# Full attention: the weighing of a head's values in one burst per head, a new instruction order on all engines, and a shorter pipeline

### Which function is being tuned?

```python
q, k, v = (split(q), split(k), split(v))
scores = jnp.einsum('bhqd,bhkd->bhqk', q, k) * scale
# second attention: scores = (q.k + q_stp.cross_kv) * temp
attn = jax.nn.softmax(scores, axis=-1)
ctx = jnp.einsum('bhqk,bhkd->bhqd', attn, v)
```

### What does the change do?

`weigh` handles all eight key tiles of a head in one burst, waits for all sixteen exponentials of the head, and signals `pv_done` after every key tile and not after every four. An `exponential` of the next head may overwrite a key tile as soon as that tile has been weighed. The step of TensorE is now: the burst of one head, then the sixteen `score_for_max` of another, with scores 2 to 15 of a third and 0 and 1 of a fourth between them. VectorE's `maximum` 13 to 15 of a head move to the start of its next step, ahead of `row_maxima`, `invert` and `finish`, which now stand together. ScalarE does all sixteen exponentials of a head in one step. A head passes TensorE in three steps after its first and not in four.

```diff
-    MISC_JOBS = [("row", 1), ("turn", 4)]
+    MISC_JOBS = [("row", 1), ("turn", 3)]
...
-                wait(pool, pv_done, 2 * (it - RING) + 2)
+                wait(pool, pv_done, QT * (it - RING) + QT)
...
-            def weigh(h, grp):
+            def weigh(h):
                 it, r, turn = h
-                pe.wait_ge(exp_done, UNITS * it + 8 * grp + 8)
-                if grp == 0:
-                    pe.wait_ge(v_taken, it + 1)
-                    wait(pe, o_taken, it)
-                for kt in range(4 * grp, 4 * grp + 4):
+                pe.wait_ge(exp_done, UNITS * it + UNITS)
+                pe.wait_ge(v_taken, it + 1)
+                wait(pe, o_taken, it)
+                for kt in range(QT):
                     for j in range(QUARTERS):
                         mm = pe.matmul(O[VW * j:VW * (j + 1), :], vh[:, r, kt, :], probs[:, kt, j * QW:(j + 1) * QW],
                                        start=(kt == 0), stop=(kt == QT - 1))
-                mm.then_inc(pv_done, 1)
+                    mm.then_inc(pv_done, 1)
...
 (exponential)
-                if k % 8 == 0:
-                    wait(act, pv_done, 2 * (it - 1) + k // 8 + 1)
+                if k % 2 == 0:
+                    wait(act, pv_done, QT * (it - 1) + k // 2 + 1)
```

More of the change, by code:

```diff
@@ L885, in step @@
             def step(t, u, turn):
-                h0, h1, h2, h3, h4 = (stage(t, u, turn, lag) for lag in (0, 1, 2, 3, 4))
+                h0, h1, h2, h3 = (stage(t, u, turn, lag) for lag in (0, 1, 2, 3))
                 if h3:
[L888 to L919, removed]
+                    weigh(h3)
                 if h0:
                     score_for_max(h0, 0)
-                if h3:
-                    score(h3, 13)
+                if h2:
+                    score(h2, 2)
                 if h0:
                     score_for_max(h0, 1)
-                if h3:
-                    score(h3, 14)
+                if h2:
+                    score(h2, 3)
+                if h1:
+                    max_row(h1)
                 if h0:
                     score_for_max(h0, 2)
-                if h3:
-                    score(h3, 15)
+                if h2:
+                    score(h2, 4)
                 if h0:
@@ L934, in step @@
                 if h2:
[L935 to L939, removed]
+                    score(h2, 5)
                 if h0:
@@ L942, in step @@
                 if h2:
-                    score(h2, 2)
+                    score(h2, 6)
                 if h0:
@@ L946, in step @@
                 if h2:
-                    score(h2, 3)
+                    score(h2, 7)
+                if h2:
+                    score(h2, 8)
                 if h0:
@@ L950, in step @@
                 if h2:
-                    score(h2, 4)
-                if h4:
-                    turn_output(h4)
+                    score(h2, 9)
                 if h0:
                     score_for_max(h0, 7)
-            over_heads(pe, step, 4, beside.get("pe", {}))
+                if h2:
+                    score(h2, 10)
+                if h0:
+                    score_for_max(h0, 8)
+                if h2:
+                    score(h2, 11)
+                if h2:
+                    score(h2, 12)
+                if h0:
+                    score_for_max(h0, 9)
+                if h2:
+                    score(h2, 13)
+                if h0:
+                    score_for_max(h0, 10)
+                if h2:
+                    score(h2, 14)
+                if h0:
+                    score_for_max(h0, 11)
+                if h2:
+                    score(h2, 15)
+                if h0:
+                    score_for_max(h0, 12)
+                if h1:
+                    score(h1, 0)
+                if h0:
+                    score_for_max(h0, 13)
+                if h1:
+                    score(h1, 1)
+                if h0:
+                    score_for_max(h0, 14)
+                if h3:
+                    turn_output(h3)
+                if h0:
+                    score_for_max(h0, 15)
+            over_heads(pe, step, 3, beside.get("pe", {}))
         @block.scalar
@@ L968, in take_output @@
                 it, r, turn = h
-                act.wait_ge(pv_done, 2 * it + 2)
+                act.wait_ge(pv_done, QT * it + QT)
                 wait(act, turned, it - 1)
@@ L975, in exponential @@
                 act.wait_ge(st_done, UNITS * it + k + 1)
-                if k % 8 == 0:
-                    wait(act, pv_done, 2 * (it - 1) + k // 8 + 1)
+                if k % 2 == 0:
+                    wait(act, pv_done, QT * (it - 1) + k // 2 + 1)
                 act.activation(probs[:, k // 2, (k % 2) * CH:(k % 2 + 1) * CH], ST(r, k), ACT.Exp).then_inc(exp_done, 1)
             def step(t, u, turn):
-                h0, h1, h2 = (stage(t, u, turn, lag) for lag in (0, 1, 2))
+                h1, h2, h3 = (stage(t, u, turn, lag) for lag in (1, 2, 3))
+                if h2:
+                    exponential(h2, 0)
+                if h2:
+                    exponential(h2, 1)
+                if h3:
+                    take_output(h3)
+                if h2:
+                    exponential(h2, 2)
+                if h2:
+                    exponential(h2, 3)
+                if h1:
+                    take_row(h1)
+                if h2:
+                    exponential(h2, 4)
+                if h2:
+                    exponential(h2, 5)
                 if h2:
                     exponential(h2, 6)
+                if h2:
                     exponential(h2, 7)
+                if h2:
                     exponential(h2, 8)
+                if h2:
                     exponential(h2, 9)
+                if h2:
                     exponential(h2, 10)
+                if h2:
                     exponential(h2, 11)
+                if h2:
                     exponential(h2, 12)
+                if h2:
                     exponential(h2, 13)
+                if h2:
                     exponential(h2, 14)
+                if h2:
                     exponential(h2, 15)
[L993 to L1005, removed]
+            over_heads(act, step, 3, beside.get("act", {}))
         @block.vector
@@ L1039, in step @@
                 if h1:
-                    row_maxima(h1)
[L1041 to L1047, removed]
+                    maximum(h1, 13)
+                if h1:
+                    maximum(h1, 14)
+                if h1:
+                    maximum(h1, 15)
+                if h1:
+                    row_maxima(h1)
                 if h4:
                     invert(h4)
-                if h0:
-                    maximum(h0, 6)
-                    maximum(h0, 7)
                 if h4:
@@ L1055, in step @@
                 if h0:
+                    maximum(h0, 0)
+                if h0:
+                    maximum(h0, 1)
+                if h0:
+                    maximum(h0, 2)
+                if h0:
+                    maximum(h0, 3)
+                if h0:
+                    maximum(h0, 4)
+                if h0:
+                    maximum(h0, 5)
+                if h0:
+                    maximum(h0, 6)
+                if h0:
+                    maximum(h0, 7)
+                if h0:
                     maximum(h0, 8)
+                if h0:
                     maximum(h0, 9)
+                if h0:
                     maximum(h0, 10)
+                if h0:
                     maximum(h0, 11)
+                if h0:
                     maximum(h0, 12)
-                    maximum(h0, 13)
-                    maximum(h0, 14)
-                    maximum(h0, 15)
             over_heads(dve, step, 4, beside.get("dve", {}))
```

### Where does the old version spend its time?

How to read it: one execution, slowest core, us unless ns; L and a number is a source line. 1 busy time by engine, 2 the same in 40 slices (tenths; PEclk the granted TensorE clock), 3 DMA queues, 4 the chain that set the end, 5 groups by cost and what they waited for, 6 DMA issues and landing times.

```text
span 4021.8 us, 95883 instructions
## 1 busy us (share of the span) xinstructions
PE 3913.3 (97%) x32396; PEld 2815.8 (70%) x32396; DVE 2987.0 (74%) x5305; ACT 2685.2 (67%) x7154; POOL 2150.0 (53%) x1351
## 2 busy tenths in 40 slices
PE   8999999999689999999999999999999999999998
PEld 4666546666346777777777777777777777777777
DVE  6888558886778777777777777777777777777775
ACT  3777537776647666677767667676766767666775
POOL 2000010000138777777777777777777777776764
PEclk8999989999799999999999999999999999999999
DMA  6111143220130001110012000120011100111110
GB/s 165 44 47 42 21 126 78 56 52 21 63 124 22 19 23 44 39 43 19 23 53 55 22 18 21 53 54 19 22 45 39 44 18 22 52 55 26 24 25 22
DMA packets 103125, 177.24 MB, mean 44 GB/s; under 512 B 27140, under 2 KB 61728, under 8 KB 102560
## 3 DMA queue, kind: packets, MB, share of 16 engines
q1 hardware_dynamic: 101920, 169.54, 15.7%
q0 software_dynamic: 768, 2.10, 0.3%
HBM read 94.77 MB, written 23.07 MB: 29 GB/s over the span
## 4 chain that ended last, share of the span: by engine, by line
PE 69%; POOL 0%; DVE 0%; issue 0%; ACT 0%; POOLq 0%; ACTq 0%; DVEq 0%
PE PS L2385 24%; PE PS L2489 11%; PE PS L2465 8%; PE PS L2504 7%; PE PS L2454 5%; PE PS L2426 5%; PE PS L2435 4%; PE PS L2405 2%; PE PS L2395 2%; PE PS L2493 1%; PE PS L2474 1%; PE PS L2371 1%; POOL rinv L2304 0%; DVE rot L2740 0%; POOL swp L2294 0%
## 5 line engine op out<-in xcount | busy, mean ns | idle before, releaser
L2385 PE MATMUL PS<-B,xT 128*128 128x512 f32 x2304 | 1055.2, 594 | 1.5 <-POOL hidden L2275 1.5
L2330 POOL TENSOR_TENSOR probs<-probs,prob_recip 128x512 f32<-128x512 f32 x384 | 569.1, 1484 | 394.3 <-DVE prob_recip L2769 394.3
L1014 DVE TENSOR_REDUCE maxima<-PS 128x1 f32<-128x512 f32 x1024 | 632.3, 680 | 110.9 <-PE PS L848 110.5
L2385 PEld LDWEIGHTS PS<-B,xT 128*128 128x128 f32 x2304 | 424.0, 191 | 384.0 <-issue 373.7
L978 ACT ACTIVATE probs<-PS 128x512 f32<-128x512 f32 x1024 | 520.2, 602 | 155.6 <-PE PS L862 155.0
L2294 POOL TENSOR_TENSOR swp<-raw,table 128x512 f32<-128x512 f32 x384 | 611.2, 1602 | 3.8 <-DVE ss L2711 3.7
L2640 ACT ACTIVATE probs<-probs,neg 128x128 f32<-128x128 f32 x1536 | 596.7, 401 | 7.1 <-DVE neg L2763 6.0
L2304 POOL TENSOR_TENSOR rinv<-ssm,power 128x32 f32<-128x32 f32 x96 | 524.5, 5463 | 3.1 <-DVE ssm L2718 2.3
L2489 PE MATMUL PS<-xnT,B 128*128 128x128 f32 x3840 | 475.4, 275 | 0.9 <-issue 0.9
L2489 PEld LDWEIGHTS PS<-xnT,B 128*128 128x128 f32 x3840 | 451.5, 192 | 2.2 <-issue 2.1
L848 PE MATMUL PS<-k_stack,q_stack 112*128 112x512 f32 (+1 forms) x1024 | 429.9, 441 | 8.0 <-PEq L715 5.2
(11 more groups left out here) (281 smaller groups left out, 7343.4 us busy)
## 6 DMA issues: line engine op xcount, KB each, us to landing
V_window<-V SPq DMA_DIRECT2D x180, 256.0 KB, 2.9
B<-in_L_ffn_Wqkv SPq DMA_DIRECT2D x18, 1024.0 KB, 5.6
B<-in_L_ffn_W SPq DMA_DIRECT2D x18, 640.0 KB, 4.7
q_stack<-spin_qk SPq DMA_DIRECT2D x128, 80.0 KB
k_stack<-spin_qk SPq DMA_DIRECT2D x128, 80.0 KB
tok_qk<-H SPq DMA_DIRECT2D x32, 256.0 KB
q_stack<-tok_qk SPq DMA_DIRECT2D x128, 64.0 KB, 2.7
k_stack<-tok_qk SPq DMA_DIRECT2D x128, 64.0 KB, 2.7
```

The source lines that it names most:

```text
L1014: dve.tensor_reduce(maxima[:, k // 2, k % 2:k % 2 + 1], SM(r, k), AX.X, ALU.max).then_inc(sm_maxed, 1)
L2330: pool.tensor_tensor(view, view, psr[:, 4 * q:4 * q + 4].rearrange("p (h o) -> p h o", o=1) .to_broadcast([P, 4, P]), ALU.mult).then_inc(p ...
L2385: mm = pe.matmul(wide(kind, half, j), xT[:, k, at:at + P], rhs, start=(k == 0), stop=(k == DC - 1))
```

### How fast was the old version?

| | before |
|---|---|
| time, median of 3 | 4022.95 us |
| span of the profiled execution | 4021.8 us |
| instructions | 95883 |
| PE busy | 3913.3 us (97%) |
| DVE busy | 2987.0 us (74%) |
| ACT busy | 2685.2 us (67%) |
| POOL busy | 2150.0 us (53%) |
| `score_for_max`, PE L848 | 1024 matmuls, 429.9 us |
| `score`, PE L862 | 1024 matmuls, 393.3 us |
| `weigh`, PE L873 | 4096 matmuls, started 97.9 to 987.3 us |
| `maximum`, DVE L1014 | 1024, 632.3 us, idle before them 110.9 us |
| `exponential`, ACT L978 | 1024, 520.2 us, idle before them 155.6 us |

### Did it help?

New time over old: 1.0052, so slower.

| | before | after |
|---|---|---|
| time, median | 4022.89 us (4 runs, 4022.3 to 4023.8) | 4044.43 us (4 runs, 4043.71 to 4044.52) |
| span of the profiled execution | 4021.8 us | 4042.6 us |
| ratio after / before | | 1.0052, 95% interval 1.0039 to 1.0064 |
| VectorE, maxima: busy, idle before them | 632.3, 110.9 us | 618.3, 128.9 us |
| first attention, first score to last division | 67.4 to 476.9 us | 66.8 to 486.3 us |

What follows compares the result with a forecast made beforehand. TensorE bounded the kernel before, VectorE would after: 8.5 + 0.17 + 0.33 + 3.31, about 12.3 us a head. At 0.24 us more over some 58 heads, 14 us less 1 us saved gave 4036 us, likely 4015 to 4050.

Steps and rivals of the forecast that it cites:

- TensorE bounds it: Kernel before: TensorE bounds the head of 12.06 us; VectorE is busy 42.8 us of 50, ScalarE 35.6.
- VectorE becomes the bound: Steady heads after the change: VectorE takes over as the bound, and a head costs about 0.24 us more.
- thirteen maxima: VectorE behind the burst: thirteen maxima pass before the last score matmul, 0.54 + 13 x 0.61 = 8.5 us.
- 0.54 us from TensorE's restart to the first maximum: Behind the burst: VectorE's first maximum starts 0.54 us after TensorE resumes.
- 0.17 us from a freed bank to the matmul: TensorE waiting for a bank: it restarts 0.17 us after the unit that freed it.
- one burst of eight tiles therefore costs about 1.86 + 1.45 = 3.31 us: TensorE's merged weighing: one burst takes about 3.31 us, 0.4 us less than two, and saves one entry.
- The entry to the burst: TensorE, from the preceding score matmul to the start of weighing: 0.33 us.
- TensorE alone would need about 11.5: Changed kernel: TensorE alone would need about 11.5 us a head, against about 12.3 us forecast.
- ScalarE's fourteen exponentials: ScalarE after the change: 14 x 0.506 = 7.1 us with about 1 us of start, ending just in time.
- 58 steady heads at 0.24 us more each, less 1 us for fill and drain: Whole run: some 58 steady heads add 14 us; the shorter lag saves 1 us in fill and drain.

### Why was the prediction right in its direction, and what it mis-sized?

The prediction gave 4036 us with 4015 to 4050, and slower as the likeliest; 4044.4 us was measured.

**The main cause.** With the change TensorE needs less time and waits much more. VectorE takes the maxima of the rows and ScalarE the exponentials, each from three banks that TensorE fills. With the maxima and the exponentials both cut to half their columns a head took 11.62 us in the changed kernel and 11.94 us in the kernel before: alone, TensorE saves 0.32 us a head. But the complete kernels take 12.48 and 12.05 us, so waiting for the other two engines grew from 0.11 to 0.86 us. VectorE is the first of the two: with only the maxima cut the head fell to 12.20 us, and with only the exponentials cut it stayed at 12.48 us. The whole time with the maxima cut, 4015.4 us, fell by more than the steady heads explain: the first heads became faster too, and ran at a granted clock of 1.00 where the changed kernel had 0.66 (70 to 95 us).

- **"TensorE bounds it" before.** Right: taking work from the two other engines gave only 0.11 us a head.
- **"VectorE becomes the bound"; thirteen maxima stand between the burst and the last score matmul.** Right, and shown by the run with the maxima cut. The terms were 0.54 us from TensorE's restart to the first maximum (measured 0.54), thirteen maxima of 0.61 us (0.604), and 0.17 us from a freed bank to the matmul (0.07; the 0.17 was read from a bank that ScalarE frees). Restart to last score matmul came to 8.46 us instead of 8.66.
- **The step that failed, by the size of a term: "one burst of eight tiles therefore costs about 1.86 + 1.45 = 3.31 us".** It takes 3.59 us. I took the second half at the recorded length of the first half's weight loads, 1.45 us. But the loads come in fours every 0.216 us, and only the first two fours come at once, so that 32 loads look like 1.45 us when they stand alone and cost 8 x 0.216 = 1.73 us when they are added to others (the 64 loads of the long burst are recorded as 3.18 us, 1.73 more than 1.45); 1.86 + 1.73 = 3.59. One burst therefore saves 0.13 us over two of 1.86 us, not 0.4. The entry to the burst, 0.43 us and not 0.33, was the other term too low; there the last score matmul stands behind the transposes of the output. Where the burst was split, the group behind the transposes was entered in 0.43 us and the one that had none before it in 0.33 us. Together with the 8.46 us of the point before: 8.46 + 0.43 + 3.59 = 12.48 us a head, where I had 12.3.
- **"TensorE alone would need about 11.5".** 11.62 us measured.
- **ScalarE's fourteen exponentials "end just in time".** The last one ends at 320.1 us and the next burst starts at 321.12 us, so it does not hold the burst. But ScalarE holds the scores inside the step: the head stopped at 12.20 us with VectorE relieved and at 11.62 us with both. Speeding up VectorE alone did not bring back the 12.05 us a head of before.
- **58 steady heads at 0.24 us more each, less 1 us for fill and drain.** Measured 0.43 us for a steady head, +13.4 and +14.0 us in the two attentions, less 3.4 us each in fill and drain. The ends saved more than I counted, 1.4 us in each fill and 2.0 us in each drain, and gave part of the mis-sized burst back. So the 4036 us are nearer to the measurement than their terms are: that part is luck. The sum also lacked that every sixth step is longer than the others, by 0.25 to 0.43 us after and by some 0.15 us before.

The weight loads in the kernel before, from three narrow timelines, and in the changed kernel, from two:

```profile
309.66 0.13 PEld L873 LDWEIGHTS PS<-probs,v_head 128*32 128x32 f32 x4
309.88 0.13 PEld L873 LDWEIGHTS PS<-probs,v_head 128*32 128x32 f32 x4
...
310.74 0.13 PEld L873 LDWEIGHTS PS<-probs,v_head 128*32 128x32 f32 x4
```

```profile
310.82 0.13 PEld L872 LDWEIGHTS PS<-probs,v_head 128*32 128x32 f32 x4
311.04 0.13 PEld L872 LDWEIGHTS PS<-probs,v_head 128*32 128x32 f32 x4
```

The pace is the same, 0.22 us to the rounding, with a signal after every 32 loads and with one after every 8. So the new signals cost TensorE nothing that the trace shows. The Trainium skill, page "TensorE: Matmul & The Clock Gate", section "The cost: per-tile semaphore tail", says that increments by every tile's matmul are done one after the other and gives each about 26 ns at the tail of the group; seven more of them would be 0.18 us by that page, an estimate. The trace shows nothing of it here, where 0.43 us lie between two increments: 3.59 us is 1.86 plus eight steps of 0.216 us, with nothing left over.

Where the weighing begins and ends, TensorE stops: 0.33 to 0.43 us from the last score matmul to the first weighing one, where score matmuls otherwise start 0.234 us apart, 0.41 us of idle weight loading behind each group, and 0.34 us from the first score behind it to the second. The Trainium skill, page "TensorEngine Tiling (Array Packing)", section "Key Properties", says that changing the tiling mode drains TensorE; the rows fit that, since `weigh` uses a 128 by 32 tiling (`128*32` in the rows) and the scores the whole array, though no run changed the tiling alone. One such pair of changes less a head is where TensorE's saving of 0.32 us comes from, by the distances: 0.13 us of the burst itself, and some 0.1 us each at the entry and at the first score behind it.

**What stays open.** How the loss divides between the one long burst and the new order was not settled. With the weighing split into two groups at the middle of the new step a head took 12.41 us, 0.07 us less than with one; with the order around the second group changed, 12.73 us. So the split alone does not bring 12.05 back in the two places tried. The old order with one long burst was not run, since by its semaphores it would stand still: there the first exponentials of the next head would wait for a burst that stands behind scores that wait for those exponentials.

### What carries over to other kernels?

When a burst on the bounding engine is merged, ask how long the consumers' buffers last. Three banks at 0.61 us bridge 1.83 us: two stretches of 1.86 us left the consumer idle for 0.82 and 0.94 us a head, one of 3.59 us for 2.06 us at once, and a consumer that was busy 86% of the time before did not catch up behind it. Take the marginal cost of a longer burst from the pace inside it (here 0.216 us for four loads) and not from the recorded length of a short one. And in an in-order queue that feeds two consumers, a wait for the slower moment of one is paid by the other: moving two scores by one place each cost 0.32 us a head.

### What did the runs show of the hardware that was not expected?

- TensorE's granted clock falls to its lower level (0.50) in the first heads of an attention in every kernel with whole maxima: before from about 70 to 94 us, after from 71 to 88 us. With the maxima cut in half it stays at 1.00 in the first attention, in all three such runs. In the five microseconds ahead of it (65 to 70 us) TensorE is busy 3.2 us before, 3.1 us after and 3.7 us with the maxima cut.
- A maximum over 256 columns of PSUM comes about every 0.45 us (1.36 us for three) and one over 512 every 0.604 us: half the columns save a quarter.
- Every sixth step is longer: 12.73 to 12.91 us after, 12.17 to 12.22 us before. Six heads are one turn of the loop. With the maxima cut in half it is gone (12.15 to 12.23 us in all steady steps), with only the exponentials cut it stays (12.73 to 13.01 us). So it is on VectorE that 0.25 to 0.5 us are lost at the loop's end, and they show in full only where VectorE has no time to spare. That the branch itself is the reason was not tried.
